# First stage: queries' and keys' pieces stored once per chunk of four tiles in place of twice

**Profiler page.** The page is one execution under the profiler, slowest core; times in us unless marked ns, Lnnn a source line. Parts: engine busy times, 40 slices in busy tenths (PEclk is TensorE's granted clock), DMA queues, the critical chain, the costliest instruction groups (busy, mean ns, idle before and its releaser), DMA issues.

```text
span 1744.2 us, 46067 instructions
## 1 busy us (share of the span) xinstructions
PE 1606.8 (92%) x13312; PEld 913.1 (52%) x13313; DVE 1159.4 (66%) x2565; ACT 968.4 (56%) x1788; POOL 615.1 (35%) x1004
## 2 busy tenths in 40 slices
PE   4877859999999999999999999999999899998776
PEld 2777844555555555555555555555555355554333
DVE  5777777777777777777777777777776244444555
ACT  1666636666666666666666666666666333333332
POOL 1433316882223222322322232223223333332554
PEclk8899979999999999999999999999999899999998
DMA  5567760210111121112111111111120355555776
GB/s 148 156 205 222 219 172 16 54 31 31 45 46 30 30 61 31 30 30 61 30 30 38 53 30 30 52 39 30 30 61 8 104 173 171 173 172 158 236 233 217
DMA packets 126983, 160.85 MB, mean 92 GB/s; under 512 B 28352, under 2 KB 77504, under 8 KB 126816
## 3 DMA queue, kind: packets, MB, share of 16 engines
q1 hardware_dynamic: 108336, 121.15, 22.7%
q0 software_dynamic: 12992, 35.77, 7.4%
q10 hardware_dynamic: 5616, 3.45, 0.7%
HBM read 99.03 MB, written 61.15 MB: 92 GB/s over the span
## 4 chain that ended last, share of the span: by engine, by line
PE 71%; DVE 8%; DMA 6%; issue 5%; POOL 3%; ACT 2%; SPq 2%; DVEq 0%; POOLq 0%; ACTq 0%
PE PS L1213 27%; PE PS L1160 25%; PE PS L1264 11%; DMA arena<-expert_rows,cur 4%; PE PS L1225 3%; DVE pm L971 3%; DMA arena<-in_x 2%; PE PS L1246 2%; POOL token_of_place L522 1%; DVE arena L1034 1%; SPq L398 1%; DVE arena L853 1%; SPq L390 1%; DVE arena L1035 1%; ACT arena L667 1%
## 5 line engine op out<-in xcount | busy, mean ns | idle before, releaser
L971 DVE TENSOR_REDUCE pm<-PS 128x1 f32<-128x512 f32 (+3 forms) x1280 | 731.2, 602 | 279.2 <-PE PS L1160 272.7
L719 ACT ACTIVATE arena<-PS 128x512 f32<-128x512 f32 (+1 forms) x1152 | 607.5, 574 | 257.5 <-PE PS L1160 254.5
L1160 PE MATMUL PS<-arena 96*64 96x512 f16 (+7 forms) x5120 | 721.7, 353 | 29.0 <-DVE PS L964 14.8
L1213 PE MATMUL PS<-arena 128*33 128x512 f32 (+3 forms) x2560 | 659.6, 531 | 0.7 <-POOL arena L533 0.7
L1160 PEld LDWEIGHTS PS<-arena 96*64 96x64 f16 (+1 forms) x5120 | 353.8, 110 | 351.8 <-issue 140.3
L533 POOL TENSOR_SCALAR_AFFINE_SELECT arena<-arena 128x256 f32<-128x256 f32 (+1 forms) x256 | 111.0, 434 | 398.7 <-ACT arena L719 395.1
L1213 PEld LDWEIGHTS PS<-arena 128*33 128x33 f32 x2560 | 173.4, 111 | 83.4 <-POOL arena L533 2.8
L1160 PE MATMUL PS<-later,deny 128*64 128x128 f16 x1024 | 174.7, 222 | 0.0
L1264 PE MATMUL PS<-w_hi,arena 128*128 x576 | 172.2, 381 | 0.3 <-issue 0.3
L736 ACT ACTIVATE arena<-PS 128x1024 f16<-128x1024 f32 x72 | 73.8, 1024 | 150.6 <-PE PS L1246 150.6
L548 POOL TENSOR_TENSOR arena<-bv_bc,rden 128x128 f32 (+1 forms) x128 | 51.1, 399 | 236.4 <-DVE rden L984 235.9
(11 more groups left out here) (178 smaller groups left out, 1582.3 us busy)
## 6 DMA issues: line engine op xcount, KB each, us to landing
expert_rows<-arena SPq DMA_DIRECT2D x72, 256.0 KB, 2.0
arena<-q_pieces SPq DMA_DIRECT2D x96, 128.0 KB, 2.5
arena<-k_pieces SPq DMA_DIRECT2D x96, 128.0 KB, 2.8
v_rows<-arena SPq DMA_DIRECT2D x8, 1056.0 KB, 6.7
arena<-v_rows SPq DMA_DIRECT2D x32, 264.0 KB, 3.1
arena<-in_x SPq DMA_DIRECT2D x8, 1024.0 KB, 7.4
xn_rows<-arena SPq DMA_DIRECT2D x16, 512.0 KB, 5.9
q_pieces<-arena SPq DMA_DIRECT2D x32, 256.0 KB, 5.2
```

The costliest lines, as they stand in the source:

```text
L719: a.activation(probs[kk % 4][:, a_ * CH:a_ * CH + w], PS[:, s2_bank(k, x), 0:w], ACT.Exp, scale=SCALE).then_inc(s["exp_done"], 1)
L971: v.reduce_max(pm[:, c, r, p:p + 1], PS[:, S1_BANK[n], 0:w], AX).then_inc(s["s1_done"], 1)
L1160: last = t.matmul(PS[h:h + P // 2, bank, cols], lhsT[:, h:h + P // 2], rhs, start=start, stop=stop)
L1213: last = t.matmul(PS[rows_, 6 + c % 2, CH - wds[a]:CH], v_sb[pu % 2][:, j + a, :], probs[pk % 4][:, a * off:a * off + wds[a]], start=p_ in ...
```

**Timings so far.**

| | us |
|---|---|
| time, median of 3 runs | 1745.94 (1745.4 to 1747.23) |
| time of the profiled execution | 1746.32 |
| its span | 1744.2 |
| first stage (stores from the first at 55 to the first load of a head at 241.8) | about 187 |
| TensorE busy | 1606.8 (92% of the span) |
| VectorE busy | 1159.4 |
| ScalarE busy | 968.4 |

**Reference program.**

```python
x = L0_attn_x                                   # (2, 2048, 512), float32
xn = layernorm(x)
xh = xn.reshape(B, S, H, HD)                    # 16 heads of 32
c = layernorm(einsum('bhsd,hld->bhsl', xh, Wdkv)) * ln_g + ln_b      # L = 128
q_lat = einsum('bhsd,hdl->bhsl', xh, einsum('hij,hlj->hil', Wq, Wuk))
scores = einsum('bhsl,bhtl->bhst', q_lat, c) / sqrt(128)             # causal
v = einsum('bhsl,hld->bhsd', c, Wuv)
oh = einsum('hed,bhsd->bhse', Wo_h, softmax(mask(scores)) @ v)
attn = oh.reshape(B, S, E) @ Wo.T + bo
ffn = mean of the top 2 of 8 experts, relu(xn @ expert_w[e] + expert_b[e])
out = x + attn + ffn
```

**Modification.** The queries' stores and the keys' stores run once per chunk, after its last tile, and each moves the whole buffer (512 KB, in runs of 1024 bytes in DRAM). Before, they ran after the second and the fourth tile and moved half of it (256 KB, in runs of 512 bytes). There is one semaphore for the queries and one for the keys in place of two each. ScalarE's wait ahead of `q_hi` and `k_hi` is for both stores of the whole previous chunk. Stores of values and rows, and the loads of x, stay as they are.

```diff
@@ wait_stored
-                engine.wait_ge(s[f"q_out{h}"], count(16 * 2 * B * NC))
-                engine.wait_ge(s[f"k_out{h}"], count(16 * 2 * B * NC))
+                engine.wait_ge(s["q_out"], count(16 * 2 * B * NC))
+                engine.wait_ge(s["k_out"], count(16 * 2 * B * NC))
@@ SyncE, keys (step p stores tile p's)
-                if at and at[2] % 2:
-                    n, u, tl, ii = at
-                    h = tl // 2
+                if at and at[2] == CT - 1:
+                    n, u, tl, ii = at
                     sp.wait_ge(s["kl_done"], count(n + 1))
                     for z, a in enumerate((k_hi, k_lo)):
-                        sp.dma_start(k_v[z][u][:, :, ds(ii * CH + h * 2 * P, 2 * P)],
-                                     a[:, :, h * 2 * P:(h + 1) * 2 * P]).then_inc(s[f"k_out{h}"], 16)
-                    if tl == CT - 1:
-                        sp.wait_ge(s["v_done"], count(n + 1))
-                        sp.dma_start(v_v[u][:, :, ds(ii * (CT * V1), CT * V1)],
-                                     v_st[u].rearrange("p h t f -> p h (t f)")).then_inc(s[f"v_out{u}"], 16)
+                        sp.dma_start(k_v[z][u][:, :, ds(ii * CH, CH)], a).then_inc(s["k_out"], 16)
+                    sp.wait_ge(s["v_done"], count(n + 1))
+                    sp.dma_start(v_v[u][:, :, ds(ii * (CT * V1), CT * V1)],
+                                 v_st[u].rearrange("p h t f -> p h (t f)")).then_inc(s[f"v_out{u}"], 16)
@@ SyncE, queries (step p stores tile p + 2's)
-                if at and at[2] % 2:
-                    n, u, tl, ii = at
-                    h = tl // 2
+                if at and at[2] == CT - 1:
+                    n, u, tl, ii = at
                     sp.wait_ge(s["ql_done"], count(n + 1))
                     for z, a in enumerate((q_hi, q_lo)):
-                        sp.dma_start(q_v[z][u][:, :, ds(ii * CH + h * 2 * P, 2 * P)],
-                                     a[:, :, h * 2 * P:(h + 1) * 2 * P]).then_inc(s[f"q_out{h}"], 16)
+                        sp.dma_start(q_v[z][u][:, :, ds(ii * CH, CH)], a).then_inc(s["q_out"], 16)
@@ ScalarE
-                    act.wait_ge(s[f"q_out{tl // 2}"], count((ii * B + u) * 32))
+                    act.wait_ge(s["q_out"], count((ii * B + u) * 32))
@@ ScalarE
-                    act.wait_ge(s[f"k_out{tl // 2}"], count((ii * B + u) * 32))
+                    act.wait_ge(s["k_out"], count((ii * B + u) * 32))
```

More of the change, by code:

```diff
@@ L196, in layer_kernel @@
             "xt_done y_ps q_ps g_ps prod_done var_done sd_done rs_done xr_done tr2_ps xrt_done qh_done ql_done "
-            "k_ps kh_done kl_done vv_ps v_done lg_done dve_rows dve_gates x_out0 x_out1 q_out0 q_out1 k_out0 k_out1 v_out0 v_out1 "
+            "k_ps kh_done kl_done vv_ps v_done lg_done dve_rows dve_gates x_out0 x_out1 q_out k_out v_out0 v_out1 "
             "ld0 ld1 b_zero s1_ps s1_done mx_done row_at row_in0 row_in1 row_in2 row_in3 s2_ps exp_done mask_at mask_done "
```

**Effect.** Change in run time: +1.1%.

The changed kernel took 1766.17 us (median of 6 runs, 1763.48 to 1768.53) against 1746.01 us before (6 runs, 1745.4 to 1748.31) in the same comparison: a ratio of 1.0112, 95% interval 1.0099 to 1.0125. It is slower by about 20 us. The profiled execution took 1761.6 us with a span of 1759.7 us, the fastest of the eight executions of the changed kernel, so the trace shows 15.5 us of the loss; where the other 4 to 5 us of a median execution lie, no trace here shows.

A forecast was written before the change was run, and what follows sets the result against it. The DMA queue was taken to bound the first stage once per chunk, then VectorE and ScalarE; -4 (earlier x), +10 (query buffer) and +1 (last keys' store) were summed to about +6 us: 1752 us, between 1743 and 1764.

The forecast's parts named there:

- The place of the loss: First stage, next chunk's first query tile: ScalarE waits for the queries' store behind the load of x, +10 us.
- The size of that wait: Query buffer wanted at 166.7, free at some 168.2: about 1.5 us in each of seven chunks, +10 us.
- Four microseconds from an earlier load of x: First stage: longer runs let the load of x land 0.7 us earlier in six chunks, -4 us.
- The keys' buffer: First stage: waiting for the keys' buffer takes up to 1 us, within the idle 5.33 us except in the last chunks.
- The last store at the end of the stage: End of first stage: last store of keys, ahead of the first head's loads, is twice as large, +1.2 us.
- The sum: Whole kernel: -4 + 10 + 1, written as about +6 us, so 1752 us; attention part unchanged.
- The strongest way to the other side: 1024-byte runs as fast as the longest, queue drains over 2 us earlier per chunk: 1739 us; over 0.2% faster 0.18.

**Why the prediction of 1752 us was right in its direction and wrong in its size.**

The main cause of the measured 20 us is a lost buffer. Before, the two halves of the one buffer of queries were stored apart, and the first half was free long before the next chunk wanted it. Now the first tile of a chunk may be written only when a store has landed that SyncE issues right after the tile before it, behind a load of 1 MB on the same queue: in one chunk issued at 168.00 us and landed at 176.8. With a second buffer for the queries, and all stores as large and in the same order as in the change, 1748.57 us were left, 0.22% above the kernel before, where the change itself is 1.12% above. With that wait alone, and no store changed, the kernel took 1772.37 us, 27.7 us more than the 1744.7 us of before. The step of the prediction that failed is that longer runs would let the load of x land 0.7 us and the whole queue drain 1.4 us earlier in each chunk: neither came, so the gain of 4 us is missing and the wait is larger than it was priced.

Four kernels give the loss step by step, as a share of the kernel before: the wait for the queries alone costs 1.60%; with the whole buffers stored late as well, and the wait for the keys, but still in runs of 512 bytes, it is 1.70% (not clear of the 1.60% by its interval); with runs of 1024 bytes, which is the change, 1.12%; and the change without the wait for the queries costs 0.22%.

Point by point:

- **The place of the loss: right.** The prediction named the wait for the queries' store behind the load of x as the strongest term. The trace after has it: ScalarE waits seven times, 13.0 us in all, 2.2 us in five of the chunks.
- **The size of that wait: the first step that failed.** It was put at 1.5 us a chunk, from a queue that drains 1.4 us earlier thanks to longer runs, and so lets the store land some 17.4 us after the keys' store of the chunk is issued. It landed 18.6 us after it (158.17 to 176.8). The rate of the keys' stores was about right (346 GB/s measured, 340 estimated), yet the whole queue didn't drain earlier than before: the 5.3 MB of a chunk had moved 18.6 us after the issue of the keys' store, against 18.4. With the wait alone added to the old transfers the landing was at 18.8 us and the wait 2.57 us; with late stores in 512-byte runs they were 19.5 and 2.50. So storing late cost about what the longer runs gave. The rates that the estimate of 340 leans on were also not clean: the stretch at 382 GB/s, read as that of long runs, moved 0.76 MB, of which the store of rows in long runs can be at most 0.52 MB, so that short runs of queries or keys were in it too (an estimate from the issues on the queue).
- **Four microseconds from an earlier load of x: didn't come.** In the four chunks in the middle the load landed 14.5, 14.4, 14.7 and 14.7 us after the keys' store was issued, against 13.6, 14.2, 14.9 and 14.5 before, and VectorE waited 7.7 us for it in all, as before (7.4). In the third of them the load was issued 1.3 us earlier against the keys' store (6.0 us behind it in place of 7.3) and then took 1.0 us longer to land (8.6 us against 7.6). Why is open.
- **Behind the wait, the TensorE clock: not in the sum, and its price is open.** The prediction took the wait for the buffer as the whole price. But TensorE waits too, 5.94 us against 3.91 before. Its granted clock in the stretch from 178 to 182 us is 0.50, the 1.2 GHz level, and its first 12 matmuls took 1.46 us, where 0.84 us were enough before, when the clock fell a microsecond later. Half a chunk later ScalarE waits 0.38 us for the keys' matmuls, and the time from the queries' copy to the next store of keys is 8.48 us against 7.96. In this chunk that is 0.5 us on top of the 2.18. Over the four chunks in the middle, 11.3 us were lost with 8.7 us of waits, so 0.7 us each. That all of it is the clock was not tried, and one run speaks for caution. Read in stretches of 0.25 us, TensorE worked at half its clock for 6.8 us in these four chunks before and for 18.2 after; with two buffers for the queries it was still 12.2, and the chunks took only 0.2 us more than before, on average.
- **The keys' buffer: too small.** It was said to cost up to 1 us, hidden except in the last chunks. In one of the last two chunks, where no load of x leaves idle time to hide it, ScalarE waited 2.9 us for it. The same wait of 2.9 us stands in the kernel with two buffers for the queries, where it would account for most of the 3.9 us left.
- **The last store at the end of the stage, put at +1.2 us: right size, wrong path.** From the keys' last store to the first load of a head it was 8.8 us instead of 7.5. But the attention part begins when VectorE has cleared a bank of PSUM after its routing work, not when the loads are issued. TensorE's first matmuls of that part, before and then after:

```profile
249.87 0.32 PE L1160 MATMUL PS<-arena 96*64 96x128 f16 x2 [14.78 <-DVE PS L964]
```

```profile
266.28 0.32 PE L1155 MATMUL PS<-arena 96*64 96x128 f16 x2 [14.79 <-DVE PS L959]
```

  They are 16.41 us apart, as much as the last stores of keys (234.26 and 250.66), so the larger store added nothing.
- **The sum.** Up to that last store the trace shows 13.0 us of waits for queries and 2.9 us for keys, 15.9 us of the 16.4 us by which it is later; the 2.6 us that the middle chunks lost beyond their waits nearly cancel with 2.1 us less in the chunks before and behind them. The prediction had +10, +1 and -4, which make +7 where it wrote +6. The 4 to 5 us by which a median execution is slower than the profiled one are in no trace.
- **The strongest way to the other side**, a queue that drains over 2 us earlier in each chunk so that the wait vanishes, fails by the landing at 18.6 us. The keys' half of the change does help, though: with the queries alone stored whole the loss was 1.80%, with both 1.12%. Most likely that is because half a store of keys no longer stands right ahead of the queries' store (the wait was 3.94 us with it and 2.18 without).

On run lengths the Trainium skill, page "DMA: Bandwidth & Descriptors", section "Specifications", puts the least transfer for line rate at 512 bytes; here the measurement decides otherwise: in stretches with the keys' stores, runs of 512 bytes moved at 284 GB/s and runs of 1024 at 346, both with the DMA engines full. The Trainium skill, page "Perfetto Trace Analysis", section "DMA Optimizations", advises larger transfers, for bandwidth, and smaller ones that can start sooner where the DMA engines are mostly idle. The runs agree with the first: longer runs in fewer transfers gained about 10 us. They show little of the second, where the DMA engines were full: with runs of 512 bytes and the wait in both, the kernel that stored halves as they came took 1772.37 us and the one that waited for whole buffers 1774.7.

**What to carry to other kernels.**

When stores are merged, ask first which buffer they set free, who wants it next, and what stands ahead of them on the queue at that moment; the bytes and the rate come second. A merged store needs a second buffer, or a consumer that doesn't come back before it has landed: here 2.2 us of waiting per chunk against one pair of buffers. And look at what follows a new wait, TensorE's granted clock among it: here a chunk grew by 2.8 us with 2.2 us of waiting.

**What the runs showed that was not expected.**

- The wait alone cost 27.7 us in the old order of transfers, more than the whole change: the change's longer runs, in fewer transfers, gave back about 10 us. Most of the difference in waits (22.2 us against 13.0) lies in the first and the last of the seven: 4.3 and 5.0 us against 0.5 and 1.5.
- A chunk whose transfers save DMA time (about 7 us over the whole kernel, 389 against 396) didn't have its load of x earlier. Why the old order, with shorter runs, let the queue drain as early as the new one is open: with 512-byte runs in the new order ScalarE went on 19.5 us after the keys' store (162.60 to 182.11), in the old order 18.8.
- With 512 KB of keys issued 1.7 us ahead of the queries' store the wait was 1.8 us longer (3.94 against 2.18).
- Half the TensorE clock for a while cost the stage little: with two buffers for the queries TensorE's first matmuls in a chunk still took 1.46 us in place of 0.84, and the four chunks in the middle took only 0.2 us more than before, on average.
